# The product of each z power and its gate weight moves from VectorE to GpSimd

### Which function is being tuned?

```python
def expert(w1, bb1, gg1, bbe1, w2, bb2, gg2, bbe2):
    h = jax.nn.relu(_layernorm(xf @ w1 + bb1, gg1, bbe1))
    return _layernorm(h @ w2 + bb2, gg2, bbe2)
all_out = jax.vmap(expert)(W1, b1, g1, be1, W2, b2, g2, be2)
exp_out = all_out[topk_idx, jnp.arange(BN)[:, None]]
out = jnp.sum(weights[..., None] * exp_out, axis=1)
return (out + xf).reshape(B, N, D)
```

### Which lines change?

GpSimd multiplies the powers by the gate weights itself, in the step z_rstd, right behind the power and after a wait on it. VectorE's step combine drops its product and waits for GpSimd's. A wait of z_rstd on the product of the block before becomes one on the scaling that reads it.

```diff
                 def combine(s, i):
 
                     half, t = divmod(i, s.tiles("E"))
-                    experts = slice(2 * half, 2 * half + 2)
-                    dve.wait_ge(gate_step.sem, gate_step.at(s, gate_step.per, 1))
-                    dve.wait_ge(z_r_ready.sem, z_r_ready.at(s, i + 1))
+                    dve.wait_ge(z_s_ready.sem, z_s_ready.at(s, i + 1))
                     if s.block("E") == 0:
                         dve.wait_ge(e2_loaded, LOADED[e2_loaded])
                         dve.wait_ge(y_made.sem, y_made.at(SETUP, 1))
                     if s.packed("E"):
-                        dve.wait_ge(own_step, 2)
                         dve.wait_ge(w2_loaded, LOADED[w2_loaded])
-                        dve.tensor_tensor(z_s[:, i, 0:1], z_r[:, i, 0:1], own_sum[:, :], ALU.mult).then_inc(z_s_ready.sem, 1)
-                        dve.wait_ge(z_s_ready.sem, z_s_ready.at(s, 1))
                         dve.scalar_tensor_tensor(out=tmp_tail[:, :], in0=bank(s, "z", i)[:, 0:C], scalar=z_s[:, i, 0:1],
                                                  in1=g2_rows[:, :], op0=ALU.mult, op1=ALU.mult).then_inc(tmp_ready.sem, 1)
                         return
-                    dve.tensor_tensor(z_s[:, i, :], z_r[:, i, :], g_w[:, 1 - s.par, t, experts], ALU.mult).then_inc(z_s_ready.sem, 1)
-                    dve.wait_ge(z_s_ready.sem, z_s_ready.at(s, i + 1))
                     for e in range(2):
...
                 def z_rstd(s, i):
 
                     pool.wait_ge(z_squared.sem, z_squared.at(s, i + 1))
-                    if z_s_ready.due(s, i + 1, 1):
-                        pool.wait_ge(z_s_ready.sem, z_s_ready.at(s, i + 1, 1))
+                    if tmp_ready.due(s, 2 * (i + 1), 1):
+                        pool.wait_ge(tmp_ready.sem, tmp_ready.at(s, 2 * (i + 1), 1))
                     live = 1 if s.packed("E") else 2
                     rsqrt(z_r[:, i, 0:live], z_ss[:, i, 0:live]).then_inc(z_r_ready.sem, 1)
+                    if s.packed("E"):
+                        pool.wait_ge(own_step, 2)
+                        weight = own_sum[:, :]
+                    else:
+                        half, t = divmod(i, s.tiles("E"))
+                        pool.wait_ge(gate_step.sem, gate_step.at(s, gate_step.per, 1))
+                        weight = g_w[:, 1 - s.par, t, 2 * half:2 * half + 2]
+                    pool.wait_ge(z_r_ready.sem, z_r_ready.at(s, i + 1))
+                    pool.tensor_tensor(z_s[:, i, 0:live], z_r[:, i, 0:live], weight, ALU.mult).then_inc(z_s_ready.sem, 1)
```

### What did one profiled run look like?

One profiled execution on the slowest core, in us unless ns is written; L12 is line 12 of the kernel. 1 busy time (PEld: TensorE's weight loads), 2 busy tenths in 40 slices (PEclk: granted clock), 3 DMA queues, 4 the chain that ended last, 5 costly groups with the idle time before them and its releaser, 6 DMA issues. The chain is left out here.

```text
span 270.5 us, 6702 instructions; the slowest of 8 cores (269.1 to 270.5 us)
## 1 busy us (share of the span) xinstructions
PE 248.1 (92%) x2246; PEld 200.8 (74%) x2246; DVE 186.9 (69%) x494; ACT 201.3 (74%) x537; POOL 189.3 (70%) x200
## 2 busy tenths in 40 slices
PE   0698879999999989999999999999999999999963
PEld 0666746759777658878889887888988988787831
DVE  3648979999989988867775457645455637535872
ACT  3285647985786579979999675979879889895660
POOL 8609886776787588989777455775077466877693
PEclk9999999999999999999999999999999999999985
DMA  6796056040012020000500000410120001000001
GB/s 132 202 240 211 1 127 193 2 120 0 2 57 67 1 59 2 2 4 0 159 22 2 2 2 2 118 61 0 59 62 1 1 0 61 21 0 33 29 0 63
DMA packets 12876, 14.36 MB, mean 53 GB/s; under 512 B 1786, under 2 KB 11976, under 8 KB 12844
## 3 DMA queue, kind: packets, MB, share of 16 engines
q1 hardware_dynamic: 12844, 13.95, 18.0%
HBM read 10.73 MB, written 3.21 MB: 52 GB/s over the span
## 5 line engine op out<-in xcount | busy, mean ns | idle before, releaser
L1075 PE MATMUL ring_ps<-w,h 128*128 128x256 f32 x192 | 45.3, 379 | 0.0
L2016 POOL TENSOR_TENSOR acc<-acc,tmp 128x256 f32<-128x256 f32 x48 | 35.0, 730 | 7.5 <-issue 1.8
L1075 PEld LDWEIGHTS ring_ps<-w,h 128*128 128x128 f32 x192 | 36.5, 190 | 5.1
L1956 POOL TENSOR_TENSOR prob<-prob,rden 128x784 f32<-128x784 f32 x16 | 27.7, 1739 | 6.4 <-DVE rden L1624 6.4
L1949 POOL TENSOR_TENSOR logit<-logit,lmax 128x784 f32<-128x784 f32 x16 | 25.3, 1587 | 9.2 <-DVE lmax L1615 9.2
L1861 POOL TENSOR_TENSOR z_r<-z_ss,minus_half 128x2 f32<-128x2 f32 (+1 forms) x25 | 17.4, 694 | 19.9 <-ACT z_sq_out L1386 19.8
L1386 ACT ACTIVATE z_sq_out<-ring_ps,root_eps 128x256 bf16<-128x256 f32 x48 | 22.3, 472 | 11.3 <-PE ring_ps L1075 10.4
L837 PE MATMUL ring_ps<-xn,wqkv 128*128 128x392 f32 (+2 forms) x80 | 27.5, 494 | 2.3 <-DVE xn L1594 2.3
L1827 DVE TENSOR_TENSOR z_s<-z_r,g_w 128x2 f32<-128x2 f32 x24 | 7.8, 326 | 29.2 <-POOL z_r L1861 23.0
L1329 ACT ACTIVATE h_sq_out<-ring_ps,root_eps 128x256 bf16<-128x256 f32 x48 | 22.6, 486 | 4.5 <-PE ring_ps L766 3.8
L1861 POOL TENSOR_TENSOR h_r<-h_ss,minus_half 128x2 f32<-128x2 f32 (+1 forms) x25 | 17.4, 697 | 9.2 <-ACT h_sq_out L1329 9.2
(11 more groups left out here) (206 smaller groups left out, 691.7 us busy)
## 6 DMA issues: line engine op xcount, KB each, us to landing
xb<-in_x_tok SPq DMA_DIRECT2D x4, 392.0 KB
t_scratch<-t SPq DMA_DIRECT2D x4, 392.0 KB
t_in<-t_scratch SPq DMA_DIRECT2D x4, 384.0 KB, 3.4
out<-acc SPq DMA_DIRECT2D x4, 384.0 KB, 2.5
xf<-in_x_feat SPq DMA_DIRECT2D x3, 392.0 KB, 3.8
h_tok<-in_w SPq DMA_DIRECT2D x1, 1024.0 KB, 10.0
w<-in_w SPq DMA_DIRECT2D x1, 1024.0 KB, 8.5
wqkv<-in_wqkv_t SPq DMA_DIRECT2D x1, 512.0 KB, 5.4
```

What stands on the lines that cost most here:

```text
L1075: mm = pe.matmul(to[:, e * C:(e + 1) * C], h[:, row, tok], w2[:, row, :], start=False, stop=(e == 1 and c == CC - 1))
L1956: pool.tensor_tensor(prob[:, p % 2, :, 0:N], prob[:, p % 2, :, 0:N], rden[:, p % 2, :].unsqueeze(2).to_broadcast([P, HEADS, N]), ALU.mult) ...
L2016: pool.tensor_tensor(mine, mine, tmp[:, n % SLOTS, :], ALU.add).then_inc(combined.sem, 1)
```

### How fast was the old version?

| what | value |
|---|---|
| time, median of 3 runs | 273.34 us (273.19 to 289.88) |
| profiled execution, time | 272.74 us |
| its span, slowest core | 270.5 us (cores: 269.1 to 270.5) |
| PE busy | 248.1 us (92%) |
| DVE busy | 186.9 us (69%) |
| ACT busy | 201.3 us (74%) |
| POOL busy | 189.3 us (70%) |
| DVE products z_s of full tiles | 24, 7.8 us in all |
| POOL powers z_r | 25, 17.4 us in all (with the tail's) |

### What happened to the run time?

New time over old: 1.0073, so slower.

The changed kernel takes 275.79 us in the median of eight executions, against 273.07 us. The ratio of 274.83 to 272.83 us is 1.0073, with a 95% interval of 1.0052 to 1.0094: 2.0 us slower. Forecast were 0.3 us more, 273.6 us in a range of 272.7 to 274.9.

What follows compares the result with a forecast made beforehand. TensorE was taken to bound the kernel where full z tiles run, so only the end counted: GpSimd free about 0.7 us later, 0.4 us back at the tail, +0.3 us on 273.34, giving 273.6 us, range 272.7 to 274.9.

Steps and rivals of the forecast that it cites:

- The price of a product: On GpSimd: 0.18 us for two columns and about 0.13 us of wait, together 0.3 us a tile, 24 times and once for the tail.
- That TensorE bounds the middle: Where full z tiles run: TensorE busy 10.00 of 10.00 us (225 to 235 us), so moving the product costs or gains almost nothing.
- The end: Behind the fourth block: only here can the change show; GpSimd free 0.7 us later, 0.4 us back, sum +0.3 us.
- Three products: In GpSimd's last unbroken stretch before the tail's power: they free GpSimd 0.9 us later, before taking off 0.17 us.
- a wait for tmp: In GpSimd's last stretch: 0.17 us already waited for tmp, taken off the 0.9 us, leaving about 0.7 us.
- ScalarE's sums: At the tail: ScalarE's sum is there at 265.00 us, GpSimd's last addition ends at 265.03; no shift of the sum was priced.
- The tail's own product: At the tail: 0.3 us on GpSimd where VectorE's ended 0.70 us behind the power, so 0.4 us back.
- The forecast's way to a slower end: On GpSimd: a product costing 0.70 us, 0.83 with its wait, puts the last power 2.3 us later, tail gives nothing back: 275.7 us.

### Why was the prediction wrong?

Stretches here run from GpSimd's first power of a z tile to the last z matmul ("the middle") and from there to the end of VectorE's last addition ("the end"), medians of cores 4 to 7; times of single instructions there are core 4's unless a word says otherwise.

**The main cause.** GpSimd's products delay what stands behind them in its list, at two places that TensorE or the end waits for: the middle took 103.86 us instead of 102.59 and the end 10.35 instead of 9.39, 2.22 us in all. The forecast had nothing for the middle and 0.3 us for the end.

**The price of a product was right.** The forecast worked out 0.3 us for a product of two columns on GpSimd, with the wait on the power. It measured 0.195 us and 0.14 us of wait, 0.31 us of the queue.

**That TensorE bounds the middle, so that a later product costs nothing there, failed.** The forecast read one full stretch, 225 to 235 us, where TensorE is indeed busy for 10.00 of 10.00 us in both kernels. It did not look at each stretch in which z tiles run. At 160 us GpSimd stands behind: it has two pairs of additions to do ahead of the third tile's power. With its products the third tile's scaling on VectorE begins 0.41 us later against the first power (7.35 us instead of 6.94). Of that, 0.32 us is one product in GpSimd's queue, which puts the third power later (6.28 us instead of 5.96), and 0.09 us the longer way from the power to the scaling (0.37 us instead of 0.28). TensorE then waits 0.48 us for the bank which that scaling frees, where it had not waited, and 0.84 us instead of 0.4 for the bank freed by the VectorE addition behind it. The first of the five blocks of tokens takes 40.54 us instead of 39.69, and 39.73 with only its six products put back on VectorE. In all, 1.27 us were lost ahead of the last z matmul, where the forecast had zero.

**Part of that loss is not GpSimd's time but a gap in VectorE's own list.** In the changed kernel VectorE stands idle for 0.28 us ahead of a sum in the first block, waiting for nothing that the profile shows. On all eight cores the gap follows VectorE's 443rd recorded instruction, waits counted. In the kernel before, that instruction is an addition of 0.42 us, and no gap follows it. With an idle product added to VectorE, which brings the count of before back to this place, the 443rd is that addition again and the gap is gone; the sum begins 10.82 us behind the first power instead of 11.18, though the third scaling is as late as in the changed kernel (7.34 us), and 0.37 of the 0.85 us came back. So of the first block's loss 0.48 us is the later scaling and 0.37 us is where the gap falls. Such gaps, 0.28 to 0.31 us, also follow the 187th and the 315th instruction in every kernel that was run. The Trainium skill's Runtime: NRT & Kernel Launch, section Instruction fetch mechanics, says that each engine streams its instructions in blocks of 256 and that crossing from one block to the next is mostly hidden. Gaps at fixed counts agree with such boundaries, but they stand 128 recorded instructions apart here, and the measurement decides. That the engine waits for its instructions is argued, not shown: the trace of core 4 records instruction transfers of 8 KB at 165.52 and 167.16 us, and none in the gap, 166.20 to 166.48 us.

**The end was the right place, but mis-sized: +0.96 us instead of +0.3.** GpSimd reaches the tail's power 7.15 us behind the last z matmul instead of 5.82, that is 1.33 us later where 0.7 was forecast. Three products stand in the last unbroken run of work and put it 0.93 us later, as forecast (a fourth falls where GpSimd had been idle for 0.43 us). Two terms beside them were wrong. First, the forecast took off 0.17 us as a wait for tmp. It is still there: the profile had named VectorE's tmp as its end, but it is the same 0.17 us after the change, where tmp is early and the profile names GpSimd's own addition; it is the wait between two chained additions. Second, that run of work itself begins late. On core 4 it starts 3.37 us ahead of the last z matmul's end, and 3.74 before: GpSimd's power for the tail's h (the experts' first half) stands behind a product and a gap of 0.21 us in GpSimd's list, ScalarE waits for that power (2.05 us instead of 1.48), and so ScalarE's sums for the next z power come later too. The forecast took ScalarE's sums as fixed. The tail's own product gave back 0.38 us, as forecast.

**What shows the cause.** An extra product on GpSimd that nobody uses, added to the old kernel, cost 0.35 us to the last z matmul and 0.60 behind it, though VectorE kept its own and waited for nothing new. So the time in GpSimd's queue is enough for a loss, without any hand-over between the engines. It came to 0.94 us and not 2.22. Three differences go with that: each such product held the queue for 0.25 us instead of 0.31, neither of the gaps told of here showed, and VectorE's tail product took 0.19 us instead of 0.61. Without any product the end took 8.75 us instead of 9.39, and the whole 0.93 us less, so VectorE's product was worth 0.93 us to the time; its 7.8 us of work stood mostly in idle time. With the fourth block's products alone back on VectorE the end took 9.33 us instead of 10.35.

**The fourth block's 0.2 us.** The fourth block ahead of the last z matmul took 12.97 us instead of 12.76. GpSimd has a gap of its own there, of 0.2 to 0.3 us, behind its 320th recorded instruction; the kernel before has 320 in all, so nothing follows. Where both that gap and a product stand ahead of the power for the tail's h, as in the changed kernel and in the one with an idle product on VectorE, the stretch takes 12.97 and 12.98 us. With the fourth block's products back on VectorE (gap alone), or the first block's, which moves the gap behind that power (product alone), it takes 12.78.

**Where luck comes in.** The forecast's way to a slower end, 275.7 us, lies next to the median of 275.79 us. It stood on a product of 0.83 us with its wait; the product has 0.31, so the nearness is chance.

**What stays open.** Of the 2.22 us, 0.96 is the end, 0.48 and 0.37 the first block, 0.2 the fourth, and 0.2 the second and third. The second and third blocks' share was not tried by itself, and what the engines wait for in their gaps is not shown.

### What carries over to other kernels?

Before a small operation is moved to an engine that runs behind, look in every stretch at who waits for that engine, not in one full stretch and not at its mean load: GpSimd was busy for 70% of the span, yet its queue set when banks came free at 160 us and when the tail began. Price the operation with the wait that goes with it, and let everything that hangs on that engine move with it, the other engines' inputs too. An operation that stands in another engine's idle time is worth little when it goes: leaving out VectorE's products, 7.8 us and the tail's 0.61, gained 0.93 us, and 0.64 of that came at the end. When an engine's list grows or shrinks, look also at where its unexplained gaps fall, before and after.

### What did the runs show of the hardware?

- A product of 128x2 on GpSimd takes 0.19 to 0.20 us, in the changed kernel and in the one with an idle product, where VectorE's own product mostly ran beside it. On VectorE, in the kernel before (core 4), the product took 0.16 us, but 0.51 to 0.63 us in ten places where a GpSimd addition of 256 columns had begun 0.11 to 0.23 us earlier, the tail among them (0.61); in all ten it ended 0.01 to 0.02 us behind that addition.
- A wait of GpSimd on its own last result costs 0.08 us where it stands alone, and 0.14 us with one more wait, long met, ahead of the product.
- An engine can stand idle for some 0.3 us with nothing to wait for that the profile shows, at a fixed count in its list: on VectorE behind the 187th, 315th and 443rd recorded instruction, on GpSimd behind the 320th. Where the instruction ahead of that place is a long one (0.42 us on VectorE, 0.73 on GpSimd) no gap shows. A kernel with an idle product more was 0.39 us faster over these stretches than the same one without (113.82 and 114.21 us).
